# One product of 256 columns for both parts of the rows in the blocks of 128 rows

**Profile.** One profiled execution on the slowest core, in us unless ns is written; L12 is line 12 of the kernel. 1 busy time (PEld: TensorE's weight loads), 2 busy tenths in 40 slices (PEclk: granted clock), 3 DMA queues, 4 the chain that ended last, 5 costly groups with the idle time before them and its releaser, 6 DMA issues.

```text
span 847.6 us, 17232 instructions
## 1 busy us (share of the span) xinstructions
PE 761.5 (90%) x5906; PEld 661.7 (78%) x5906; DVE 596.3 (70%) x1277; ACT 491.5 (58%) x1130; POOL 231.3 (27%) x284
## 2 busy tenths in 40 slices
PE   2879898989998989777399999999999999999994
PEld 2657676767676767545399999999999999999993
DVE  4476878787879797765575867667676868576664
ACT  4357776777777777775245555464554645554443
POOL 3242424343444333222470403012030404030010
PEclk9899999999999999875599999999999999999998
DMA  6641010202020201142687565656665655647561
GB/s 218 229 168 60 1 60 12 82 12 81 13 81 14 81 12 35 35 160 85 239 326 250 209 219 183 240 179 231 230 225 195 245 200 222 228 152 266 201 221 57
DMA packets 28053, 126.28 MB, mean 149 GB/s; under 512 B 4076, under 2 KB 4092, under 8 KB 17504
## 3 DMA queue, kind: packets, MB, share of 16 engines
q1 hardware_dynamic: 22544, 109.80, 36.5%
q0 software_dynamic: 5456, 15.81, 5.3%
HBM read 108.42 MB, written 18.74 MB: 150 GB/s over the span
## 4 chain that ended last, share of the span: by engine, by line
PE 68%; DVE 13%; ACT 8%; issue 5%; DMA 3%; POOL 1%; SPq 0%; ACTq 0%; DVEq 0%; POOLq 0%
PE tiles L1071 6%; PE tiles L1073 6%; PE tiles L1072 6%; PE scores L1333 4%; PE scores L1332 4%; PE scores L1331 4%; PE ptb L1181 4%; PE ptb L1071 3%; PE pvb L1073 3%; PE ptb L1072 3%; PE ptb L1073 3%; PE pvb L1072 3%; PE pvb L1071 3%; PE pvb L1204 2%; PE tiles L1131 2%
## 5 line engine op out<-in xcount | busy, mean ns | idle before, releaser
L850 DVE TENSOR_TENSOR w<-scr,w 128x2048 fp32r<-128x2048 f32 x75 | 170.8, 2288 | 60.3 <-ACT w L635 60.3
L635 ACT ACTIVATE w<-scr 128x2048 fp32r<-128x2048 f32 x76 | 144.9, 1909 | 55.6 <-PE scores L1333 55.6
L617 ACT ACTIVATE scr<-scr,rsum 112x257 f32<-112x257 f32 x128 | 66.4, 519 | 62.5 <-DVE rsum L834 62.4
L486 POOL DMA_INDIRECT out_dram<-scr,tok x17 | 18.2, 1072 | 308.7 <-DVE scr L1050 306.3
L1071 PE MATMUL tiles<-c,w 128*128 128x258 f32 (+2 forms) x272 | 81.0, 298 | 18.1 <-DVE c L738 15.5
L1071 PE MATMUL tiles<-w 128*128 128x256 f32 (+1 forms) x288 | 82.9, 288 | 0.7
L1072 PE MATMUL tiles<-w 128*128 128x256 f32 (+1 forms) x288 | 81.2, 282 | 0.0
L1073 PE MATMUL tiles<-w 128*128 128x256 f32 (+1 forms) x288 | 81.2, 282 | 0.0
L1038 DVE CAST w<-scr 128x256 fp32r<-128x256 f32 (+1 forms) x144 | 42.3, 294 | 54.7 <-ACT scr L698 54.7
L1181 PE MATMUL ptb<-ident,scr 112*128 112x112 f32 x384 | 64.1, 278 | 18.4 <-ACT scr L625 16.7
L1073 PE MATMUL tiles<-c,w 128*128 128x258 f32 (+2 forms) x272 | 78.5, 288 | 0.0
(11 more groups left out here) (216 smaller groups left out, 2292.3 us busy)
## 6 DMA issues: line engine op xcount, KB each, us to landing
scr<-in_dram SPq DMA_DIRECT2D x82, 1024.0 KB, 4.8
scr<-in_dram SPq DMA_DIRECT2D x8, 750.0 KB, 4.3
scr<-slots_d SPq DMA_DIRECT2D x10, 528.0 KB, 5.5
slots_d<-rows SPq DMA_DIRECT2D x8, 528.0 KB, 11.5
xn<-in_dram SPq DMA_DIRECT2D x9, 256.0 KB
xb<-in_dram SPq DMA_DIRECT2D x8, 224.0 KB, 2.7
xr<-in_dram SPq DMA_DIRECT2D x8, 224.0 KB, 2.6
out_dram<-x SPq DMA_DIRECT2D x8, 224.0 KB, 2.7
```

The lines of the kernel that those rows point to most:

```text
L617: act.activation(probs[0:L, s, 0:IMG], probs[0:L, s, 0:IMG], ACT.Copy, scale=rsum[0:L, g, s, 0:1]).then_inc(S["normal_img"], 1)
L635: act.activation(EH[slot], raw[slot], ACT.Copy).then_inc(S["eh_done"], 1)
L850: dve.tensor_tensor(EL[slot], raw[slot], EH[slot].bitcast(F32), ALU.subtract).then_inc(S["el_done"], 1)
```

**Old kernel.**

- time, three runs: 848.98, 849.9, 4027.91 us; median 849.9 us
- profiled execution: 849.8 us, its span 847.6 us
- busy, whole span: TensorE 761.5 us (90%), VectorE 596.3 (70%), ScalarE 491.5 (58%), GpSimd 231.3 (27%)
- mean granted clock of TensorE: 0.952 of full speed
- ninth block: 797.3 to 836.7 us on TensorE
- after it: bias added at 838.20 us, last scatter of rows issued at 840.54 us

**Reference program.**

```python
gate_weights = softmax(einsum('bsd,dn->bsn', x, Wg) + bg)
topv, topi = top_k(gate_weights, 2)
h = gelu(einsum('bsd,ndh->nbsh', x, W1) + b1[:, None, None, :])    # 512 -> 1024
h = gelu(einsum('nbsh,nhf->nbsf', h, W2) + b2[:, None, None, :])   # 1024 -> 1024
eo = einsum('nbsf,nfd->nbsd', h, W3) + b3[:, None, None, :]        # 1024 -> 512
out = einsum('nbsd,bsn->bsd', eo, comb)                            # comb: topv where chosen, else 0
```

**Change tried.** It touches only blocks with `n != BLOCK`, those of 128 rows, and there the two hidden layers. The high and low parts of the rows lie in memory so that one access pattern (`x_both`, `h_both`) reaches both: for each weight block TensorE multiplies the high part with both in one product of 256 columns, whose results lie side by side in the bank, and adds low x high to the first half. VectorE sums the halves into the second half of `gel`'s slot, Gelu reads them there, and ScalarE makes the rounded copy that VectorE made.

```diff
--- before.py
+++ after.py
@@ -217,7 +217,11 @@
         hL = [w2[:, (9 + 2 * i) * PIECE:(10 + 2 * i) * PIECE].rearrange("p (c n) -> p c n", c=8) for i in range(2)]
         xTH = c2[:, 0:1024].rearrange("p (c n) -> p c n", c=NC)
         xTL = c2[:, 1024:2048].rearrange("p (c n) -> p c n", c=NC)
+
+        x_both = c2[:, 0:2048].rearrange("p (s c n) -> p s c n", s=2, c=NC)
+        h_both = [w2[:, (8 + 2 * i) * PIECE:(10 + 2 * i) * PIECE].rearrange("p (s c n) -> p s c n", s=2, c=8) for i in range(2)]
         b3s = xn
+        high = lambda m, n: hH[m // 8][:, m % 8, 0:n]
 
 
 
@@ -242,7 +246,7 @@
             "xg_done", "gate_in", "lg_done", "lg_max", "xt_done", "gate_ready", "g_exp", "g_inv", "g_weights", "g_top", "g_topi", "g_index", "g_sel", "g_mask",
             "g_sofar", "rank_ready", "rank_read", "slot_sum", "slotu_done", "table", "count_ready", "fill_ready", "filled", "slots_done", "b3_in",
             "share_set", "gathered", "row_done", "added",
-            "eh_done", "el_done", "y_piece", "hid_ready", "gel_done", "hh_done", "hl_done",
+            "eh_done", "el_done", "y_piece", "hid_ready", "pre_done", "gel_done", "hh_done", "hl_done",
             "xs_in", "xT_ready", "xTh_done", "xTl_done", "y_sb")}
         tile_ready = [sem(f"tile_ready{i}") for i in range(2)]
         tile_free = [sem(f"tile_free{i}") for i in range(2)]
@@ -695,9 +699,15 @@
                             act.wait_ge(S["hid_ready"], 16 * j + m + 1)
 
                             act.wait_ge(S["hl_done"], 16 * j + m + 1)
-                            act.activation(gel[:, m % 4, 0:n], hid[m % 4][:, 0:n], ACT.Gelu,
+                            if n != BLOCK:
+                                act.wait_ge(S["pre_done"], 16 * j + m + 1 - 16 * E)
+                            act.activation(gel[:, m % 4, 0:n], hid[m % 4][:, 0:n] if n == BLOCK else gel[:, m % 4, n:2 * n], ACT.Gelu,
                                            bias=b12s[:, bass.ds(e, 1), m:m + 1].rearrange("p a o -> p (a o)")
                                            ).then_inc(S["gel_done"], 1)
+                            if n != BLOCK:
+
+                                act.wait_ge(S["gel_done"], 16 * j + m + 5)
+                                act.activation(high(m, n), gel[:, m % 4, 0:n], ACT.Copy).then_inc(S["hh_done"], 1)
 
                     if pc < 6:
                         act.wait_ge(S["hid_ready"], 16 * j + CHUNKS[pc][-1] + 1)
@@ -1029,16 +1039,29 @@
             dve.sem_inc(S["hl_done"], 4)
             dve.sem_inc(S["y_sb"], 1)
             split_input(0, BLOCK)
+            def add_halves(j, m, n):
+
+                dve.wait_ge(S["hid_ready"], 16 * j + m + 1)
+                dve.wait_ge(S["gel_done"], 16 * j + m + 1)
+                dve.tensor_reduce(gel[:, m % 4, n:2 * n], hid[m % 4][:, 0:2 * n].rearrange("p (s n) -> p n s", s=2), AX.X, ALU.add).then_inc(S["pre_done"], 1)
+
             def expert_block(j, n, rows_done):
+                if n != BLOCK:
+                    add_halves(j, 0, n)
                 for pc in range(PIECES):
                     if pc < 6:
                         for m in CHUNKS[pc]:
                             lay, c = m // 8, m % 8
-                            dve.wait_ge(S["gel_done"], 16 * j + m + 5)
-                            dve.tensor_copy(hH[lay][:, c, 0:n], gel[:, m % 4, 0:n]).then_inc(S["hh_done"], 1)
+                            if n == BLOCK:
+                                dve.wait_ge(S["gel_done"], 16 * j + m + 5)
+                                dve.tensor_copy(high(m, n), gel[:, m % 4, 0:n]).then_inc(S["hh_done"], 1)
+                            elif c != 7:
+                                add_halves(j, m + 1, n)
                             dve.wait_ge(S["hh_done"], 16 * j + m + 1)
-                            dve.tensor_tensor(hL[lay][:, c, 0:n], gel[:, m % 4, 0:n], hH[lay][:, c, 0:n].bitcast(F32),
+                            dve.tensor_tensor(hL[lay][:, c, 0:n], gel[:, m % 4, 0:n], high(m, n).bitcast(F32),
                                               ALU.subtract).then_inc(S["hl_done"], 1)
+                            if n != BLOCK and m == 7:
+                                add_halves(j, 8, n)
                     if pc == PIECES - 1:
 
                         dve.wait_ge(S["y_piece"], 2 * j + 2)
@@ -1314,8 +1337,14 @@
                                 if pc == 2 and i == 0:
 
                                     pe.wait_ge(S["hl_done"], 16 * j + c + 5)
-                                mm = three(hid[m % 4][:, 0:n], wh[:, c, i * P:(i + 1) * P], wl[:, c, i * P:(i + 1) * P],
-                                           vh[:, c, 0:n], vl[:, c, 0:n], c == 0, c == K - 1)
+                                w_hi, w_lo = wh[:, c, i * P:(i + 1) * P], wl[:, c, i * P:(i + 1) * P]
+                                if n == BLOCK:
+                                    mm = three(hid[m % 4][:, 0:n], w_hi, w_lo, vh[:, c, 0:n], vl[:, c, 0:n], c == 0, c == K - 1)
+                                else:
+
+                                    both = x_both if pc < 2 else h_both[0]
+                                    pe.matmul(hid[m % 4][:, 0:2 * n], w_hi, both[:, :, c, 0:n], start=(c == 0), stop=False)
+                                    mm = pe.matmul(hid[m % 4][:, 0:n], w_lo, vh[:, c, 0:n], start=False, stop=(c == K - 1))
                             mm.then_inc(S["hid_ready"], 1)
                     else:
                         if pc == 6:
```

**After the run.** The kernel needs nearly the same time, 0.49% more.

| | before | after |
|---|---|---|
| median | 849.14 us (11 runs) | 853.69 us (11 runs) |
| ratio | | 1.0049, 95% interval 1.0033 to 1.0065 |
| profiled execution, its span | 849.8, 847.6 us | 856.9, 855.1 us |
| bias added to the eighth block | 797.71 us | 799.23 us |
| bias added to the ninth block | 838.20 us | 845.68 us |

One run of the kernel before took 4027.91 us and one of a kernel further on 949.96 us, at a mean granted clock of 0.735; the medians are hardly touched by either. The profiled execution of the changed kernel was longer than any of its other runs (850.7 to 856.33 us), and 1.5 us of its lead had arisen before the ninth block began. So the profile shows where the block loses time (6.0 us in this execution), and the medians say how much is lost on average (4.5 us).

What follows compares the result with a forecast made beforehand. TensorE limited the ninth block before; afterwards a chain over VectorE and ScalarE was to set the pace. 2.7 + 0.3 - 1.0 = 2 us slower gave 851.9 us, range 846 to 855.

Steps and rivals of the forecast that it cites:

- A product of 256 columns goes nearly at the pitch of one of 128: Ninth block: one of three products goes in each of 96 groups, 0.111 us each; TensorE is relieved of 10.7 us.
- The second layer becomes a chain of 5.4 us per weight piece: Second layer: split, sum, Gelu, copy, conversion take 5.4 us per piece; splits were 5.36 us apart before, so nothing gained.
- The first layer makes the splits 2.7 us late: First layer: two splits (4.5 us) between the sums of chunks 4 and 5 delay the last low part by 2.7 us.
- 0.3 us more over the next three splits: Ninth block, after the first layer's delay: another 0.3 us lost over three weight pieces.
- a pure chain of VectorE and ScalarE, 10.5 us: Block's end, to the addition of the bias: some 10.5 us instead of 11.5, counted as 1.0 us gained.
- Table loads at each Copy between Gelus, 870 us: Rival: each Copy makes ScalarE reload tables, some 16 loads of over a microsecond, about 870 us; slower by over 2%: 0.03.
- the second term: The 0.3 us added over three weight pieces, after the 2.7 us of the first layer.
- the third: The 1.0 us taken off for the block's end, some 10.5 us instead of 11.5.

Runs made afterwards that it cites:

- a kernel further on: The changed kernel plus products nobody reads, into an unused bank, where TensorE stood idle; 854.75 us, ratio 1.0065, the 949.96 us run included.

**Why the prediction came out right, and where two of its terms were short.**

The forecast was 851.9 us, 2 us more than the 849.9 of before and no difference at 2%; measured were 853.69 us against 849.14, ratio 1.0049 (1.0033 to 1.0065), 4.5 us more. The main cause is the one it named: the sums put VectorE in front of every Gelu, and VectorE and ScalarE also have to split the weights (ScalarE converts a piece to its high part, VectorE subtracts to get the low one), in their written order. With the load of the next block's rows moved ahead of the weight pieces, the ninth block took 43.47 us with the sums and ScalarE's rounding copies, and 33.52 us without them; in the kernel before it took 40.49. Without them the whole kernel took 843.36 us, ratio 0.9919.

**A product of 256 columns goes nearly at the pitch of one of 128, so TensorE is relieved of 10.7 us.** Right, a little high: with the products alone a pair went every 0.23 us, where three had taken 0.33, so some 10 us for 96 groups.

**The second layer becomes a chain of 5.4 us per weight piece.** Right: with the granted clock held at its full level by idle products one split started 5.35, 5.34 and 5.65 us after the other, and in the changed kernel the last two of the three periods were 5.34 and 5.63 us, while TensorE needed 3.7. In the period of 5.34 are a split 2.29, a sum 0.42 (0.40 was estimated), Gelu 0.40, copy 0.31 and conversion 1.90 us. The Trainium skill ("TensorE: Matmul & The Clock Gate", section "Architectural detail: the array is 16× 32×32, not 1× 128×128") says that ScalarE and VectorE take their instructions strictly in order. The trace agrees: the low part of chunk 4, an instruction of 0.28 us whose input ScalarE had ready at 808.11 us, began at 810.66 us, behind two splits of 4.49 us together and a sum.

**The first layer makes the splits 2.7 us late.** Right: the split of piece 5, the last of W2, began 15.76 us after the block's start (814.99 - 799.23), before it was 12.87 (810.58 - 797.71), 2.9 us later. Its row in the kernel before:

```profile
810.58 2.29 DVE L850 TENSOR_TENSOR w<-scr,w 128x2048 fp32r<-128x2048 f32 x1 [0.35 <-ACT w L635]
```

**0.3 us more over the next three splits.** Short: the third of them began 33.09 us after the start, before 28.95 (826.66 - 797.71); less the 2.9 these are 1.25 us. TensorE had stood idle for 2.03 us in the second layer's first chunk, its granted clock was then 0.50, which is 1.2 GHz, from 810.5 to 817.5 us, and VectorE waited for chunk 10, 2.5 us. With the clock held up by idle products it was 0.26 us. That this is so near to 0.3 is in part luck: two of the periods were as long as before, and all of it lies in the third.

**From that third split on (the next block's first piece; the forecast calls it the fifth split, it is the sixth of the block) a pure chain of VectorE and ScalarE, 10.5 us.** This is the step that failed: it took 13.36 us (845.68 - 832.32), before 11.54. Overlooked was the load of the next block's rows, issued in order behind four weight pieces, each waiting for a split; the transposes ahead of W3 waited 5.67 us for it, and W3's products then came 0.43 instead of 0.23 us apart, at granted clock 0.50. With that load alone moved ahead of the pieces, the same stretch took 10.36 us, near the forecast; with the load left late but the clock held up, 11.38 us. So of the 3.0 us between 10.36 and 13.36 the wait itself is about 1.0 and the clock behind it 2.0. The sign was there before the change: the transposes waited 0.91 us for the same load.

The Trainium skill ("TensorE: Matmul & The Clock Gate", section "HAM oscillation — how this bites in real kernels") describes a kernel in which waits for transfers throw TensorE back to half its clock, so that the next work starts slow. The trace agrees, with 0.50 behind the 5.67 us of waiting for the load; the same 0.50 stood behind the gap of 2.03 us, which was a wait for VectorE.

**Table loads at each Copy between Gelus, 870 us.** Did not happen: in the first layer ScalarE went through Gelu and copy of a chunk every 0.75 us, which leaves no room for a load.

Added up from the block's start in the profiled execution: 2.9 us in the first layer, 1.25 in the second, 13.36 - 11.54 = 1.8 behind them, 6.0 us in all (46.45 against 40.49). Put the second term as with the clock held up (0.26) and the third as with the load early (10.36 - 11.54 = -1.2), and 2.0 us are left, the size that was forecast for the chain. This is a sum over two runs; none had both remedies and the splits where they were. The block times of 43.47 us with the load early and of 43.49 us with the clock held up therefore hold about 1 us of the other loss each. With the load early and two splits moved behind the first layer, which kept the clock full up to 835 us, the block took 43.37 us, and in these is a new wait, ScalarE's 5.92 us for a sum behind three splits in one go. How much of this reaches the average is less sure: with the load moved the ratio to the kernel before was 1.0038 (1.0012 to 1.0064), which overlaps the changed kernel's 1.0049, and with the clock held up it was 1.0065 (1.0041 to 1.0089). The step from the forecast 2 to the measured 4.5 us is thus located by the profile, not proved by the medians.

**What to carry to other kernels.**

When an engine that is at its limit is given less work, ask what its idle time then waits for: here the saving of some 10 us turned into a chain over two other engines where sums and rounding copies were added, and with the products alone largely into a wait for a load whose result nobody used (851.1 us with it, 843.4 with the load moved ahead). Follow one period of the busiest in-order helpers, with the new instruction in its place among the long ones, before counting a gain on the engine that is relieved; and follow the loads that these helpers release.

**What the runs showed of the hardware.**

- A gap of 1.6 to 2 us on TensorE was followed by 0.50 of the clock: from 811 us in the changed kernel, right behind a gap of 2.03 us, and from 808 us with the products alone, 2 us behind the end of a gap of 1.61 us. In both kernels, whose products come in pairs of 256 and 128 columns, the granted clock was full again later in the second layer, 1.00 from 821 us in the changed one.
- The length of a gap alone did not decide: the clock fell from 810 us on after gaps of 0.29, 0.46 and 0.31 us in the kernel with three products and the sums, and stayed full through gaps of 0.81, 0.42, 0.23 and 0.87 us in the one with the splits moved. What made the difference was not tried.
- With three products of 128 columns and the sums the lower clock stayed for 34 us of unbroken work, and the kernel took 869.6 us. The same products had run at full clock in the kernel before, which never let TensorE idle in these layers. So the level depended on what had gone before, not on the products alone; why it came back in the kernels with the pairs and not in this one was not tried.
- A reduction of 128 x 256 to 128 x 128 in PSUM, reading pairs 128 elements apart, took 0.42 us; 128 x 128 through Gelu 0.40, through a copy 0.31.
